# Twenty-four of 64 state products on POOL in place of twelve, and ScalarE's table loads placed by hand

### What does this kernel compute?

```python
# layer 1: x = x + out_proj(silu(modulated layernorm(attention(layernorm(x)))))
q, k, v = (xn @ w + b for ...)            # 16 heads of 16
y = softmax(q k^T + mask) v
x = x + silu(layer_norm(y) * (1 + scale) + shift) @ out_w + out_b
# layer 2
x_in, z = split(in_proj(modulated_layernorm(x)))
u = silu(causal_conv4(x_in) + conv_b)
dt_r, B, C = split(u @ x_proj_w.T)
dt = softplus(dt_r @ dt_proj_w.T + dt_proj_b)
A = -exp(A_log)
def step(h, ...):                         # over 64 time steps
    h = h * exp(dt_t[:, :, None] * A) + (dt_t * u_t)[:, :, None] * B_t[:, None, :]
    y = einsum("bdn,bn->bd", h, C_t)
x = x + gate * ((y + u * D_param) * silu(z)) @ out_proj_w.T
```

### What does the change do?

Products with C of 24 units go to POOL, in place of the first unit of 12 quads: `POOL_C` now lists units, not quads. They are dense among units 16 to 36 and sparse elsewhere; each stands behind the `bu` four units later, as before. On ACT a second kind of table load, of a set with Tanh and Exp, is written by hand: behind the first deviation's Ln and Exp, ahead of the first Tanh of u, and ahead of the first Tanh of z; the load for the step sizes' Ln moves from unit 38 or 39 to unit 35. There are six loads per tile, as before. Some of ACT's and PE's other work moves by a unit or two.

```diff
 STEP_AT = (40, 41, 49, 50)
 
 EXP_AT = (3, 16, 19, 22, 36, 39, 46, 48)
-TURNED_AT = (9, 21, 24, 28, 38, 42, 48, 52)
-YR_AT, YZ_AT = 2, (3, 3, 4, 4)
-H_AT, TH_AT = (7, 7, 8, 8), (9, 10)
+TURNED_AT = (10, 21, 24, 28, 37, 42, 48, 52)
+YR_AT, YZ_AT = 2, (3, 3, 3, 3)
+H_AT, TH_AT = (6, 7, 7, 8), (9, 10)
 X1R_AT, X1Z_AT = 17, (18, 18, 19, 19)
 MIX_AT = (22, 22, 23, 23)
 XR_AT, XZ_AT, AFFINE_AT = 24, (29, 30, 33, 36), (55, 56)
-Q_AT, K_AT, C_AT = (58, 59), (61, 61), (1, 1, 5, 9)
+Q_AT, K_AT, C_AT = (58, 59), (61, 61), (1, 1, 3, 11)
 PRE_AT, THU_AT = (26, 27, 30, 31), (28, 29, 32, 34)
-KEEP_AT = (53, 54)
+KEEP_AT, LOG_AT = (53, 54), 35
 THZ_AT = (51, 52, 11, 12)
-XD_AT, SP_AT, B_AT = 38, (39, 40, 48, 50), (62, 63, 4, 5)
+XD_AT, SP_AT, B_AT = 36, (38, 40, 48, 50), (62, 63, 3, 5)
 
 ADD_AT = (53, 54, 59, 60)
 DTU_AT, OUT_ADD_AT = (45, 46, 54, 55), (18, 21)
 
 BEHIND = {
     -1: ("S0", "B2", "C2", "B3", "YN"), 0: ("T0", "C3", "Z2", "Z3"), 1: ("OUT", "S1"), 2: ("O", "S2", "V0"), 3: ("S3", "V1", "T1", "X"),
-    4: ("PV0", "T2", "U0"), 5: ("PV1", "U1", "T3", "PV2"), 6: ("U2", "PV3", "U3", "S4"), 7: ("XD", "S5"),
-    8: ("DT0", "T4", "DT1", "PV4", "T5"), 9: ("S6", "S7", "PV5", "DT2"), 10: ("T6", "DT3", "PV6"),
+    4: ("PV0", "T2", "U0"), 5: ("PV1", "U1", "T3", "PV2"), 6: ("U2", "PV3", "U3", "S4"), 7: ("XD", "S5", "T4"),
+    8: ("DT0", "DT1", "PV4", "T5"), 9: ("S6", "S7", "PV5", "DT2"), 10: ("T6", "DT3", "PV6"),
     11: ("Z0", "T7", "Z1"), 12: ("XN", "PV7", "Q0", "Q1"), 13: ("K0", "K1", "B0"),
     14: ("B1", "C0", "C1"),
 }
 
-POOL_C = (0, 1, 2, 3, 4, 7, 9, 10, 11, 12, 13, 15)
+POOL_C = (0, 1, 4, 8, 12, 16, 17, 18, 20, 21, 24, 25, 28, 29, 30, 32, 33, 34, 36, 40, 44, 48, 52, 60)
 
 
 
@@ -241,7 +241,7 @@
 
         def pool_c(k):
 
-            return sum(n * QD < k for n in POOL_C)
+            return sum(n < k for n in POOL_C)
 
         def vec_c(k):
 
@@ -445,14 +445,13 @@
                     pool.wait_ge(scanned, i * UNITS + (k + 1 - BU_RING))
                 nc.gpsimd.tensor_tensor(bu[:, k % BU_RING], rep4[:, c % 2, 1, q], b_rep[:, g], ALU.mult).then_inc(bu_ready, 1)
 
-            def times_c(i, before, products, n):
-
-                k = n * QD
-                if n < NG:
-                    (before if n < 2 else products).taken(pool, f"C{n}")
+            def times_c(i, before, products, k):
+
+                if k < NG * QD:
+                    (before if k < 2 * QD else products).taken(pool, f"C{k // QD}")
                 pool.wait_ge(scanned, i * UNITS + (k + 1))
                 slot = hp[:, k % HP_RING]
-                nc.gpsimd.tensor_tensor(slot, slot, c_rep[:, n % NG], ALU.mult).then_inc(pool_ch, 1)
+                nc.gpsimd.tensor_tensor(slot, slot, c_rep[:, k // QD % NG], ALU.mult).then_inc(pool_ch, 1)
 
             def times_step(j, products, m):
 
@@ -471,16 +470,18 @@
                 for k in range(UNITS):
                     if work.scan:
                         times_b(i, work.last.front, work.front, k)
-                        if k >= QD and k % QD == 0 and k // QD - 1 in POOL_C:
-                            times_c(i, work.last.front, work.front, k // QD - 1)
+                        if k - QD in POOL_C:
+                            times_c(i, work.last.front, work.front, k - QD)
                     if work.middle and k in DTU_AT:
                         times_step(i + 1, work.front, DTU_AT.index(k))
                     if work.tail and k in OUT_ADD_AT:
                         add_x1(i - 1, OUT_ADD_AT.index(k), y_taken_before_out(i))
                     if work.attention and k in ADD_AT:
                         add_out_b(i + 2, ADD_AT.index(k))
-                if work.scan and IC * NG - 1 in POOL_C:
-                    times_c(i, work.last.front, work.front, IC * NG - 1)
+                if work.scan:
+                    for k in range(UNITS - QD, UNITS):
+                        if k in POOL_C:
+                            times_c(i, work.last.front, work.front, k)
 
             run(pool.Fori, body)
 
@@ -497,6 +498,10 @@
             def with_log():
 
                 nc.scalar.preload_act_table_set("natural_log_exp_and_others")
+
+            def with_tanh():
+
+                nc.scalar.preload_act_table_set("exp_and_others")
 
             def inverse_deviation(which, count):
 
@@ -568,6 +573,8 @@
                 nc.scalar.activation(pre[:, m % 2], products.bank(f"U{m}"), ACT.Identity, scale=conv_w[:, m, TAPS - 1:TAPS], bias=conv_b[:, m:m + 1]).then_inc(pre_ready, 1)
 
             def tanh_u(j, products, m):
+                if m == 0:
+                    with_tanh()
                 products.taken(act, f"U{m}")
                 if not isinstance(j, int) or j > 0:
                     act.wait_ge(dtu_ready, j * IC - (IC - m - 1))
@@ -669,12 +677,14 @@
                     tanh_u(j, products, THU_AT.index(k))
                 for m in range(2):
                     if k == THZ_AT[m]:
+                        if m == 0:
+                            with_tanh()
                         tanh_z(j, products, m)
                 if k == XD_AT:
                     take_xd(products)
+                if k == LOG_AT:
+                    with_log()
                 if k in SP_AT:
-                    if k == SP_AT[0]:
-                        with_log()
                     softplus(j, products, SP_AT.index(k))
                 for n in range(2):
                     if k == KEEP_AT[n]:
@@ -884,9 +895,9 @@
                 v.tensor_tensor_scan(hp[:, k % HP_RING], da[k % 2][:], bu[:, k % BU_RING], 0.0, ALU.mult, ALU.add).then_inc(scanned, 1)
 
             def times_c(i, before, products, k):
-                if k % QD == 0 and k // QD in POOL_C:
+                if k in POOL_C:
                     return
-                if k < NG * QD and k % QD < 2:
+                if k < NG * QD:
                     (before if k < 2 * QD else products).taken(vec, f"C{k // QD}")
                 vec.wait_ge(scanned, i * UNITS + (k + 1))
                 slot = hp[:, k % HP_RING]
@@ -1121,7 +1132,7 @@
             def sum_states(i, n):
 
                 pe.wait_ge(ch_ready, i * VEC_C + vec_c(n * QD + QD))
-                if n in POOL_C:
+                if pool_c(n * QD + QD) > pool_c(n * QD):
                     pe.wait_ge(pool_ch, i * len(POOL_C) + pool_c(n * QD + QD))
                 for q in range(QD):
                     ins = t.matmul(acc[SD * q:SD * q + SD], sel_red[:], hp[:, (n * QD + q) % HP_RING], start=False, stop=(n % NG == NG - 1),
```

### What does the profiler show before the change?

How to read it: one execution, slowest core, us unless ns; L and a number is a source line. 1 busy time by engine, 2 the same in 40 slices (tenths; PEclk the granted TensorE clock), 3 DMA queues, 4 the chain that set the end, 5 groups by cost and what they waited for, 6 DMA issues and landing times.

```text
span 2868.6 us, 38258 instructions
## 1 busy us (share of the span) xinstructions
PE 2024.0 (71%) x10696; PEld 939.6 (33%) x10696; DVE 2540.1 (89%) x3453; ACT 1630.9 (57%) x2901; POOL 2022.7 (71%) x1380
## 2 busy tenths in 40 slices
PE   5787686777768778676777778677676867766454
PEld 3543242332423334232333424234242333422111
DVE  1439999999899999999999999999999999999997
ACT  2456565655656466565646656565565656556542
POOL 0017785968768587776859778596876859688897
PEclk9788788888878778887878878778897877878765
DMA  3132224333323432323343232433242343323340
GB/s 119 32 95 61 63 63 97 96 82 79 87 54 81 96 96 67 95 66 74 81 96 93 69 75 54 91 96 90 75 93 54 71 96 88 82 74 89 88 105 13
DMA packets 166905, 227.86 MB, mean 79 GB/s; under 512 B 31089, under 2 KB 83217, under 8 KB 166738
## 3 DMA queue, kind: packets, MB, share of 16 engines
q1 hardware_dynamic: 163186, 222.43, 32.5%
q10 hardware_dynamic: 3552, 3.84, 0.4%
HBM read 175.24 MB, written 50.99 MB: 79 GB/s over the span
## 4 chain that ended last, share of the span: by engine, by line
POOL 38%; issue 33%; DVE 15%; PE 7%; ACT 5%; DMA 1%; POOLq 1%; DVEq 0%; SPq 0%; ACTq 0%
POOL bu L446 31%; DVE hp L884 6%; POOL hp L455 4%; DVE hp L893 3%; POOL xt L435 2%; POOL gate L468 1%; PE front L1018 1%; ACT da L621 1%; PE front L1050 1%; PE front L1046 1%; DVE pre L857 1%; DVE stats L793 1%; ACT z L512 1%; POOL stage L461 1%; PE front L1112 1%
## 5 line engine op out<-in xcount | busy, mean ns | idle before, releaser
L446 POOL TENSOR_TENSOR bu<-rep,b_rep 128x512 f32<-128x512 f32 x1024 | 1571.8, 1544 | 637.9 <-DVE hp L884 606.5
L884 DVE TENSOR_TENSOR_SCAN hp<-da,bu 128x512 f32<-128x512 f32 x1024 | 1235.0, 1211 | 145.1 <-ACT da L621 120.7
L621 ACT ACTIVATE da<-rep,a_col 128x504 f32<-128x504 f32 x1024 | 698.6, 685 | 493.6 <-DVE hp L884 472.1
L893 DVE TENSOR_TENSOR hp<-hp,c_rep 128x512 f32<-128x512 f32 x832 | 649.5, 782 | 0.0
L1127 PE MATMUL acc<-hp,sel_red 128*32 128x512 f32 x2048 | 367.1, 797 | 367.4 <-DVE hp L893 367.2
L1018 PE MATMUL front<-xm,w_in 128*128 128x512 f32 x512 | 305.3, 729 | 45.6 <-ACT stage L524 26.6
L455 POOL TENSOR_TENSOR hp<-hp,c_rep 128x512 f32<-128x512 f32 x192 | 255.4, 1330 | 0.0
L1127 PEld LDWEIGHTS acc<-hp,sel_red 128*32 128x32 f32 x2048 | 45.5, 122 | 558.1 <-DVE hp L893 305.9
L461 POOL TENSOR_TENSOR stage<-stage,u 128x512 f32<-128x512 f32 x64 | 102.6, 1603 | 155.0 <-DVE stage L877 155.0
L1012 PE MATMUL front<-ident,z 128*128 128x128 f32 x256 | 64.0, 416 | 170.6 <-ACT z L512 89.0
L1018 PEld LDWEIGHTS front<-xm,w_in 128*128 128x128 f32 x512 | 106.4, 230 | 213.8 <-issue 117.4
(11 more groups left out here) (113 smaller groups left out, 2954.9 us busy)
## 6 DMA issues: line engine op xcount, KB each, us to landing
rep<-staged SPq DMA_DIRECT2D x512, 256.0 KB, 6.2
staged<-stage SPq DMA_DIRECT2D x64, 512.0 KB, 3.9
xz<-in_x SPq DMA_DIRECT2D x16, 512.0 KB
xt<-in_x SPq DMA_DIRECT2D x16, 512.0 KB, 6.3
gate<-gate_rows SPq DMA_DIRECT2D x32, 256.0 KB, 3.9
x_rows<-xt SPq DMA_DIRECT2D x16, 512.0 KB, 4.8
x_keep<-x_rows SPq DMA_DIRECT2D x16, 512.0 KB, 4.6
out_x<-gate SPq DMA_DIRECT2D x16, 512.0 KB, 3.2
```

The costliest lines, as they stand in the source:

```text
L446: nc.gpsimd.tensor_tensor(bu[:, k % BU_RING], rep4[:, c % 2, 1, q], b_rep[:, g], ALU.mult).then_inc(bu_ready, 1)
L621: nc.scalar.activation(seqs(da[k % 2][:])[:, :, 1:T], seqs(rep4[:, c % 2, 0, q])[:, :, 1:T], ACT.Exp, scale=a_col[:, u:u + 1]).then_inc(da ...
L884: v.tensor_tensor_scan(hp[:, k % HP_RING], da[k % 2][:], bu[:, k % BU_RING], 0.0, ALU.mult, ALU.add).then_inc(scanned, 1)
L893: v.tensor_tensor(slot, slot, c_rep[:, k // QD % NG], ALU.mult).then_inc(ch_ready, 1)
```

### How fast was the old version?

| | before |
|---|---|
| median of three runs | 2872.18 us |
| profiled execution, its own time | 2870.36 us |
| its span | 2868.6 us |
| busy: DVE | 2540.1 us (89%) |
| busy: PE | 2024.0 us (71%) |
| busy: POOL | 2022.7 us (71%) |
| busy: ACT | 1630.9 us (57%) |
| chain that ended last | POOL 38%, issue 33%, DVE 15%, PE 7%, ACT 5% |

### What was predicted before the run?

The prediction took DVE to bound the loop, busy for 630.54 of 680 us. Per tile 9.3 + 3 - 2.5 - 3 = 6.8 us, over 16 tiles 109: 2872 - 109 = 2763 us, range 2715 to 2815.

### What happened to the run time?

Change in run time: -5.8%.

The changed kernel takes 2704.28 us, the median of 4 runs (2701.32 to 2710.9), against 2870.43 us before beside it: a ratio of 0.9424, 95% interval [0.9399, 0.9449]. It is 166 us faster.

What follows compares the result with a forecast made beforehand.

Steps and rivals of the forecast that it cites:

- That DVE bounds the loop and POOL has room: In the loop: DVE busy 157.6 of 170 us per tile; POOL would rise from 126 to 142 and still fit.
- 9.3 us for 12 products at the mean of 0.778 us: In DVE's queue: 12 products per tile leave at 0.778 us each, saving 9.3 us in full.
- A loss of 2.5 us, since a fuller POOL stretches the other products: On DVE: the 40 products that stay get longer if long ones meet POOL's work, costing 2.5 us per tile.
- A loss of 3 us in new waits for POOL: At DVE's scans: some wait for POOL's `bu` or a quad's sum behind its products, costing 3 us per tile.
- A third of the 8.7 us that scans wait for decays: On ACT: table loads in waits and the new order cut DVE's 8.7 us wait for decays by 3 us per tile.
- The sum: Per tile: 9.3 + 3 - 2.5 - 3 = 6.8 us saved, over 16 tiles 109 us.

### Why the saving was larger than predicted

The measured outcome: the kernel went from 2870 to 2704 us, 166 us, where 109 were predicted. **The main cause is DVE's own work: DVE bounds the loop, and 12 of its 52 products per tile went to POOL. With that alone the kernel took 2768.92 us, 100 us less.** ACT's new order with its table loads in waits alone gave 2817.06 us, 52 us less. The one acts on DVE's work, the other on its waits, and the two together give 14 us more than the sum; why is not shown, as PE's clock at the start of the tiles differed too. Between the kernels before and after it differs little (0.97 to 1.00 in eight of ten tiles before, 0.99 or 1.00 in all ten after), so the 166 us hold little of it. Over ten tiles of the loop:

| | before | products alone | ACT and loads alone | both |
|---|---|---|---|---|
| ten tiles | 1699.2 us | 1628.1 us | 1669.1 us | 1583.2 us |
| DVE busy | 1579.8 | 1501.1 | 1576.4 | 1499.2 |
| DVE idle | 119.4 | 127.0 | 92.7 | 84.0 |
| scans waiting for decays | 87.2 | 86.8 | 50.1 | 49.1 |
| finish of u, 40 times | 53.3 | 32.7 | 53.3 | 32.7 |

Step by step, per tile:

- **That DVE bounds the loop and POOL has room** was right. With POOL's 12 new products cut to 8 of 512 columns, which takes 12.6 us per tile from POOL, ten tiles take 1583.6 us, the same as with them (1583.2).
- **9.3 us for 12 products at the mean of 0.778 us** was a little too much. The 12 that moved took 0.67 us each before, 8.0 us in all; the mean was pulled up by a few long ones (up to 1.8 us, nearly all in the last third of a tile), which stay.
- **A loss of 2.5 us, since a fuller POOL stretches the other products**, was mis-sized. That the long products are those that meet POOL's work was right, as said below. But the 40 that stay took 32.5 us before and 34.2 after, 1.7 us more, and with POOL's new products nearly empty it is still 1.2 us more. So most of it depends on when a product of DVE comes, not on how full POOL is. Of the rise of the mean from 778 to 855 ns, 34 ns are that short ones left (the 40 that stay had 812 before), and 43 that those are longer.
- **The gain on the other side of the same effect was missed.** Before, DVE's product stood directly ahead of the finish of u; POOL's next `bu` began while that product ran, took its turn behind it, and the finish of u then waited for `bu`: 1.75 us in place of 0.67, twice per tile. With the product gone, the finish of u comes first. The four finishes fell from 5.3 to 3.3 us per tile, with the products moved alone too, and putting one such product back made its finish 1.76 us again. With the finish of h (1168 to 910 ns, twice per tile, which came with ACT's order) this is 2.6 us per tile and repays the loss of 1.7.
- **A loss of 3 us in new waits for POOL** was the step that failed most. In the loop, scans wait 0.39 us per tile for `bu` in place of 0.14, and 0.56 for PE's sums in place of 0.61. It was put in for fear of units 16 to 36, where POOL has up to three products in four units; but there DVE has convolution and other work, so POOL has time. Only in the last tile, where DVE has no such work, does POOL bound: it is busy for 125.2 of 125.8 us, and the scans take 8.0 us longer than before, once in the whole kernel. Waits of DVE for PE's scores, which were not thought of, rose by 0.7 us.
- **A third of the 8.7 us that scans wait for decays** was too little: 3.8 us went (8.7 to 4.9), and DVE's idle time fell by 3.5 us in all. With the Tanh table's load back ahead of the Tanh of h, in place of behind the deviation's Ln and Exp, the kernel took 2765.39 us, 61 more; with all moved loads back 2763.98. So, of the loads, one of 1.28 us carries the effect.
- **The sum**: 8.1 us of DVE's busy time (8.0 - 1.7 + 2.1 + 0.5 = 8.9, less 0.7 since the records of neighbouring instructions overlap less with fewer of them, and 0.1 of small changes) and 3.5 us of idle time are 11.6 us per tile, against 6.8. The two losses of 5.5 us that stood in the sum came to about nothing. Over 16 tiles this would be 186 us. But the two tiles ahead of the last one save 8.9 and 5.3 us only, and the last one loses 8, while the start up to the first scan saves 8; that leaves the 166.

The Trainium skill, "SBUF — State Buffer", section "SBUF: two separate sides", states that a DVE operation with two SBUF inputs and a GpSimd operation that reads SBUF take one port pair as an exclusive lock, held for the whole instruction. By that rule, whoever starts second waits to the end, and the traces agree: in ten tiles of the kernel before, 150 of 560 products and finishes of u were long; all of them began while POOL's instruction ran, and they ended 0.55 us behind its end. Scans, whose `da` lies in PSUM, took 1.21 us whether POOL ran or not.

Why 1.28 us of load cost 61 us is shown in part. In every tile the unit with the load is 1.2 us longer, and some five units later PE's scores come 1.3 us later (DVE waits 2.66 us for them in place of 1.39), since the load also delayed a copy on ACT for which PE then waited 1.29 us. That is the 2 to 3 us by which the early tiles are longer. Later tiles are 5 to 6 us longer, and these start with PE at a granted clock of 0.50 (1.2 GHz), where the kernel after has 0.91 to 1.00; their first eight of 64 scans take 19.9 us in place of 17.9. The runs with one load back, with all loads back and with two products back all settled at 163.4 to 164.4 us per tile with this low clock at the start, and the run with ACT's part alone had it in seven of ten tiles. So differences between runs that cross this state hold some 2 us per tile that are not the edit's own. What puts the clock down there stays open: ahead of the start of the one tile that was compared, PE stood idle for 2.6 us in both kernels, and the clock was 0.50 behind that in one and 1.00 in the other.

### What carries over to other kernels?

Where DVE bounds a loop and POOL shares the work, give POOL the DVE instructions that stand directly ahead of another one with two SBUF operands, and put its share where DVE has other work (an even spread of the 24 was not tried). Where DVE has none, as in the last tile here, the same share makes POOL the limit. Size a moved instruction by its own rows, not by the mean of its group, and size a loss on the receiving engine stretch by stretch: it was nothing in the loop and 8 us in the last tile. A table load that stands ahead of a function whose input is ready delays all that ACT does next; put it right behind the last use of the old set, where ACT is going to wait anyway.

### What was not expected of the hardware?

- In the kernel before, a DVE product took 0.67 us in 40 places of a tile and 0.77 to 1.8 us in 12, the same places in each of ten tiles. Every long one began while a POOL instruction ran and ended 0.55 us after it. POOL pays too: its `bu` takes 1.27 us alone and 1.63 when it begins 0.16 us behind a DVE product.
- A table load took 1.28 us, and the next activation began at once (load at 1355.24, activation at 1356.53). The Trainium skill, "ScalarE: Activation LUTs", section "What ACT_TABLE_LOAD costs", has about 1283 ns for the load, which agrees, and about 1380 ns of drain beside it, which does not show here: the decay ahead of the load had ended when it began, and nothing stood idle between.
- PE's granted clock fell into the same place of each tile: in the run with one load back it was 0.50 in the first 6 us of every tile that was looked at from 841 to 1988 us, with PE busy throughout, and 0.91 to 1.00 in the kernel after. Two kernels that differ by one 1.28 us load thus differ by more than the load.
